# A static plan computed anew for a four-layer transformer kernel: another order, other banks and fewer identity products

### Which function is being tuned?

```python
# block 0: windowed self attention, top-16 cross attention, swiglu
x = x + gate * self_attn(mod(ln(x)))            # 16 heads of 16, windows of 128
x = x + gate * topk_cross_attn(mod(ln(x)), ctx) # softmax over the 16 largest of 64 scores
x = x + gate * ((silu(a) * b) @ w_m2 + b_m2)
# block 1: cross attention of ada-normed x on ada-normed ctx
# block 2: full self attention, cross attention on ln(ctx), gelu MLP (256 -> 1024 -> 256)
x = x + gate_a[:, None] * attn_out
x = x + c_attn_out
x = x + gate_m[:, None] * h
# block 3: as block 2, with ctx not normed
x = x + g_sa * x_sa
x = x + x_ca
x = x + g_ff * x_ff
```

### Which lines change?

The plan's model of time has a new term: VectorE stages of the kinds in TWO_PORTS are not started while a GpSimd instruction of the plan runs (they are put behind it, a stage of GpSimd being cut into as many steps as STEPS says), and a GpSimd part is not started until a running VectorE stage of that kind has ended. That is in the plan alone; no wait is added to the program. The tables AHEAD, AHEAD_ALONE and KEEP_BUSY are all replaced. So the order on each engine, the banks and the buffers change at every site. What is computed, the shape of each instruction and the number of all instructions but the identity products stay the same.

KEEP_BUSY asks for 133 identity products in place of 186. By site, before and after: self0 61 and 30, cross0 33 and 20, mlp0 13 and 6, cross1 6 and 5, self2 10 and 15, cross2 14 and 13, self3 13 and 16, cross3 19 and 16, mlp3 17 and 12.

The diff without the some 400 lines of each of the tables:

```diff
+TWO_PORTS = ("norm", "turn in mlp", "blocks 0", "context norm", "context keys", "up swiglu", "up gelu", "out mlp")
+STEPS = {"weights": 1, "bias gated": 2, "shift": 2, "stats": 2, "context stats": 2, "selectors": 8}
...
-AHEAD = {("bias", "self0", 0): -1286.5, ("bias", "self0", 1): -540.9, ("blocks", "self0", 0): 35.8,
...
+AHEAD = {("bias", "self0", 0): 448.1, ("bias", "self0", 1): 40.7, ("blocks", "self0", 0): -604.8,
...
-AHEAD_ALONE = {("blocks", "self0", 0, 1): 23.3, ("blocks", "self0", 1, 0): 5.1, ("blocks", "self0", 1, 1): 4.6,
...
+AHEAD_ALONE = {("bias", "self0", 0): 4, ("blocks", "self0", 0, 0): -10.9, ("blocks", "self0", 0, 1): 6.7,
...
-KEEP_BUSY = {("gate", "self0", 15): 1, ("gate", "self0", 2): 1, ("gate", "self0", 21): 2,
-             ("mod columns", "self0", "late", 0): 7, ("mod columns", "self0", "late", 2): 4,
-             ("mods", "self0", "late", 1): 10, ("out", "self0", 0, 1): 1, ("output", "self0", 0, 1): 2,
...
+KEEP_BUSY = {("gate", "self0", 2): 1, ("gate", "self0", 21): 1, ("k", "self0", 0): 7,
...
@@ -705,11 +711,13 @@
 
     def __init__(self):
         self.parts, self.needs, self.takes, self.leaves, self.table = {}, {}, {}, {}, {}
+        self.two_ports, self.steps = {}, {}
 
     def add(self, stage, cost, needs=(), takes=(), leaves=(), at_last=()):
 
         self.parts[stage] = COSTS[cost] if isinstance(cost, str) else cost
         self.table[stage] = TABLES.get(cost)
+        self.two_ports[stage], self.steps[stage] = cost in TWO_PORTS, STEPS.get(cost, 1)
@@ -752,6 +760,7 @@
         loaded, tiling = None, None
+        on_pool, on_vector = (0.0, 0.0, 1.0), 0.0
@@ -766,6 +775,10 @@
                 at = max(at, free_at.get(engine, 0.0))
+                if engine == "vector" and self.two_ports[part[0]] and on_pool[0] <= at < on_pool[1]:
+                    at = min(on_pool[1], on_pool[0] + on_pool[2] * math.ceil((at - on_pool[0]) / on_pool[2] - 1e-6))
+                if engine == "pool":
+                    at = max(at, on_vector)
                 if best is None or (at, -first[part]) < best[:2]:
                     best = (at, -first[part], part, engine)
@@ -788,6 +801,10 @@
+            if engine == "pool":
+                on_pool = (at, end, (end - at) / self.steps[part[0]])
+            if engine == "vector" and self.two_ports[part[0]]:
+                on_vector = end
```

More of the change, by code:

```diff
@@ L14 @@
+import math
 from contextlib import ExitStack
@@ L669 @@
-KEEP_BUSY = {("gate", "self0", 15): 1, ("gate", "self0", 2): 1, ("gate", "self0", 21): 2,
-             ("mod columns", "self0", "late", 0): 7, ("mod columns", "self0", "late", 2): 4,
-             ("mods", "self0", "late", 1): 10, ("out", "self0", 0, 1): 1, ("output", "self0", 0, 1): 2,
[13 rows of a table removed]
-             ("context turn", "cross2"): 1, ("output", "cross2", 0, 0): 2, ("probs", "cross2", 0, 0, 3): 2,
-             ("probs", "cross2", 1, 0, 0): 3, ("probs", "cross2", 1, 0, 1): 1, ("probs", "cross2", 1, 0, 2): 1,
-             ("split", "cross2", 1, 0): 1, ("values", "cross2", 1, 0, 1): 3, ("back", "self3", 0): 3,
-             ("core split", "self3", 0, 3): 1, ("core values", "self3", 0, 0, 0): 2,
-             ("gather", "self3", 0, "q", 2): 1, ("gather", "self3", 1, "k", 2): 2, ("raw core", "self3", 0, 0, 3): 1,
-             ("raw maxima", "self3", 0, 1, 3): 2, ("raw maxima", "self3", 0, 2, 2): 1, ("context turn", "cross3"): 1,
[4 rows of a table removed]
+AHEAD = {("bias", "self0", 0): 448.1, ("bias", "self0", 1): 40.7, ("blocks", "self0", 0): -604.8,
[4 rows of a table added]
+         ("load", "self0"): -246.6, ("load context", "self0"): -388.3, ("load mods", "self0", "early"): 28.6,
+         ("load mods", "self0", "late"): 127.8, ("load x", "self0", 0): -605.1, ("load x", "self0", 1): 963.9,
+         ("mod columns", "self0", "early"): -2894.3, ("mod columns", "self0", "late"): -31.1,
+         ("mods", "self0", "early"): -1935.9, ("mods", "self0", "late"): -86, ("norm", "self0", 0): 32.5,
[8 rows of a table added]
+         ("bias", "cross0", 1): -190.5, ("context keys", "cross0"): -25.1, ("context turn", "cross0"): -758.8,
+         ("context values", "cross0"): 19.7, ("exp", "cross0", 1): -161.2, ("gate weights", "cross0"): 239.4,
[16 rows of a table added]
+         ("context keys", "cross1"): 101.4, ("context norm", "cross1"): -377.2, ("context stats", "cross1"): -147.1,
+         ("context turn", "cross1"): -33.4, ("context values", "cross1"): 171, ("exp", "cross1", 0): 80,
[10 rows of a table added]
+         ("core scores", "self2", 1): -57.1, ("core split", "self2", 0): 7139.5, ("core split", "self2", 1): 1600.4,
+         ("core values", "self2", 0): -495.7, ("core values", "self2", 1): -193.4, ("gate weights", "self2"): -381.5,
+         ("gather", "self2", 0): -82.7, ("gather", "self2", 1): 15.7, ("k", "self2", 0): 53.5,
+         ("k", "self2", 1): -78.3, ("load", "self2"): -418.3, ("maxima", "self2", 0): 8.8,
+         ("maxima rows", "self2", 0): 2744.6, ("maxima rows", "self2", 1): 1556.8, ("norm", "self2", 0): 72,
+         ("norm", "self2", 1): 320.5, ("out", "self2", 0): -149.2, ("out", "self2", 1): 272.4,
+         ("q", "self2", 0): 1163.5, ("q", "self2", 1): -629.4, ("raw core", "self2", 0): 263.8,
+         ("raw core", "self2", 1): 57.2, ("raw maxima", "self2", 0): 513.2, ("raw maxima", "self2", 1): 1030.8,
[3 rows of a table added]
+         ("context keys", "cross2"): 25.3, ("context norm", "cross2"): -207.7, ("context stats", "cross2"): 0.8,
+         ("context turn", "cross2"): -459.7, ("exp", "cross2", 0): -81.5, ("exp", "cross2", 1): -384.6,
[14 rows of a table added]
+         ("core o4", "self3", 0): -61.4, ("core scores", "self3", 0): 768, ("core split", "self3", 0): -3,
+         ("core values", "self3", 0): -368.3, ("gate weights", "self3"): -13.1, ("gather", "self3", 0): -1546,
+         ("gather", "self3", 1): 17, ("k", "self3", 0): 9.1, ("k", "self3", 1): -420.8, ("load", "self3"): 7.2,
+         ("maxima", "self3", 0): -72.7, ("maxima rows", "self3", 0): 6535.1, ("norm", "self3", 0): 2.6,
+         ("norm", "self3", 1): 93.9, ("q", "self3", 0): 121.9, ("raw core", "self3", 0): 157.2,
+         ("raw maxima", "self3", 0): 312.2, ("stats", "self3", 0): 1.9, ("stats", "self3", 1): -265.2,
+         ("turn in", "self3", 0): -367.2, ("turn in", "self3", 1): -115.2, ("v", "self3", 0): -389,
+         ("v", "self3", 1): -1881.8, ("bias", "cross3", 0): -214.8, ("context keys", "cross3"): -1458.1,
+         ("context turn", "cross3"): 150.1, ("context values", "cross3"): -2434.2, ("exp", "cross3", 0): -731.5,
[8 rows of a table added]
@@ new lines @@
+AHEAD_ALONE = {("bias", "self0", 0): 4, ("blocks", "self0", 0, 0): -10.9, ("blocks", "self0", 0, 1): 6.7,
[7 rows of a table added]
+               ("load mods", "self0", "late", 0): 24.9, ("load mods", "self0", "late", 1): -52.5,
+               ("load mods", "self0", "late", 2): -8.3, ("load mods", "self0", "late", 3): -20.8,
+               ("load x", "self0", 0): 20.6, ("mod columns", "self0", "early", 0): 31.6,
+               ("mod columns", "self0", "early", 1): -32.2, ("mod columns", "self0", "late", 1): 4.8,
+               ("mod columns", "self0", "late", 3): 0.5, ("mods", "self0", "early", 1): 12.7,
+               ("mods", "self0", "late", 1): -75.9, ("mods", "self0", "late", 2): -1.7,
+               ("mods", "self0", "late", 3): -14, ("norm", "self0", 0, 1): 8.2, ("norm", "self0", 1, 0): 48.1,
[23 rows of a table added]
+               ("bias", "cross0", 1): -35.7, ("context keys", "cross0"): 4.7, ("context turn", "cross0"): 8.5,
+               ("context values", "cross0"): 18.8, ("exp", "cross0", 0, 0, 0): -7.2,
+               ("exp", "cross0", 0, 0, 1): -16.8, ("exp", "cross0", 0, 0, 2): -11.2, ("exp", "cross0", 1, 0, 0): 0.3,
+               ("exp", "cross0", 1, 0, 1): 37.1, ("exp", "cross0", 1, 0, 2): -19.7,
+               ("exp", "cross0", 1, 0, 3): -19.3, ("gate weights", "cross0"): 14.4, ("norm", "cross0", 0, 0): -2.7,
[41 rows of a table added]
+               ("weights", "mlp0", 5): 6.8, ("bias", "cross1", 0): -9.1, ("context keys", "cross1"): 34.5,
+               ("context norm", "cross1"): 9.1, ("context stats", "cross1"): 9.9, ("context turn", "cross1"): -1.1,
+               ("context values", "cross1"): 17.2, ("exp", "cross1", 0, 0, 1): -16.5,
[23 rows of a table added]
+               ("core scores", "self2", 0, 0, 2, 0): 13.4, ("core scores", "self2", 0, 0, 2, 1): -2.5,
+               ("core scores", "self2", 0, 0, 3, 0): 16.3, ("core scores", "self2", 0, 0, 3, 1): -1.1,
+               ("core scores", "self2", 0, 1, 0, 0): -24.1, ("core scores", "self2", 0, 1, 0, 1): 19.4,
+               ("core scores", "self2", 0, 1, 1, 0): 2.6, ("core scores", "self2", 0, 1, 1, 1): -38.7,
+               ("core scores", "self2", 0, 1, 2, 1): -46.7, ("core scores", "self2", 0, 1, 3, 0): -1.3,
+               ("core scores", "self2", 0, 2, 0, 0): 20.3, ("core scores", "self2", 0, 2, 0, 1): -4.5,
```

(107 more changed lines are left out.)

141 lines of the change are left out of this document (removed), and 514 rows, old and new, of tables (AHEAD, AHEAD_ALONE, KEEP_BUSY).

### What does the profiler show before the change?

How to read it: one execution, slowest core, us unless ns; L and a number is a source line. 1 busy time by engine, 2 the same in 40 slices (tenths; PEclk the granted TensorE clock), 3 DMA queues, 4 the chain that set the end, 5 groups by cost and what they waited for, 6 DMA issues and landing times. The chain is left out here.

```text
span 422.7 us, 9107 instructions; the slowest of 8 cores (412.8 to 422.7 us)
## 1 busy us (share of the span) xinstructions
PE 387.1 (92%) x3251; PEld 305.2 (72%) x3251; DVE 277.7 (66%) x929; ACT 240.3 (57%) x524; POOL 138.8 (33%) x186
## 2 busy tenths in 40 slices
PE   7999988878799999897999999899999989998896
PEld 6976757666698999686764455687998755446786
DVE  2335529899959797475499994657886596214464
ACT  1299965276355345486447777647633756662551
POOL 6201665685780422775000001033304142002030
PEclk9799989899999999999899999999999995599999
DMA  6994800300000300502100000030302300000000
GB/s 191 321 340 168 287 17 0 126 2 1 2 2 0 126 2 13 199 2 88 38 2 2 4 3 2 2 126 2 126 2 88 125 1 3 3 0 2 2 0 26
DMA packets 8880, 25.85 MB, mean 61 GB/s; under 512 B 930, under 2 KB 4484, under 8 KB 7556
## 3 DMA queue, kind: packets, MB, share of 16 engines
q1 hardware_dynamic: 8836, 25.27, 18.0%
HBM read 24.90 MB, written 0.26 MB: 60 GB/s over the span
## 5 line engine op out<-in xcount | busy, mean ns | idle before, releaser
L1885 DVE TENSOR_REDUCE nm<-pad 128x1 f32<-128x512 f32 x96 | 59.7, 682 | 6.7 <-PE pad L2234 6.5
L1925 PE MATMUL pad<-ident 128*128 128x128 f32 x360 | 58.8, 300 | 3.9 <-POOL ident L1335 1.7
L1400 POOL TENSOR_SCALAR rstd<-mv 128x1 f32<-128x1 f32 x36 | 8.6, 239 | 159.2 <-DVE mv L1728 157.9
L1633 ACT ACTIVATE pr<-pad 128x512 f32<-128x512 f32 x96 | 51.0, 597 | 13.9 <-PE pad L2256 11.3
L1925 PEld LDWEIGHTS pad<-ident 128*128 128x128 f32 x360 | 50.8, 207 | 10.6 <-issue 2.7
L1463 POOL TENSOR_TENSOR wL<-wM,wH 128x1024 fp32r<-128x1024 f32 x14 | 33.2, 2369 | 29.1 <-ACT wH L1611 29.1
L1831 DVE TENSOR_REDUCE mx<-pad 128x8 f32<-128x512 f32 (+1 forms) x36 | 23.6, 683 | 21.4 <-PE pad L2041 11.4
L1993 PE MATMUL pad<-hT,wA 128*128 128x256 f32 (+1 forms) x152 | 35.7, 384 | 1.7 <-ACT hT L1478 1.5
L2273 PE MATMUL pad<-pr,vp 128*32 128x256 f32 x384 | 33.5, 440 | 0.0
L1993 PEld LDWEIGHTS pad<-hT,wA 128*128 128x128 f32 x152 | 27.7, 197 | 6.4 <-ACT hT L1478 2.1
L1478 ACT ACTIVATE hT<-pad,modT 128x256 f32<-128x256 f32 (+1 forms) x32 | 16.0, 554 | 27.1 <-PE pad L1971 18.7
(11 more groups left out here) (154 smaller groups left out, 900.4 us busy)
## 6 DMA issues: line engine op xcount, KB each, us to landing
mod_late<-in_modulations SPq DMA_DIRECT2D x4, 1024.0 KB, 17.3
wM<-in_L_xcond_w_m SPq DMA_DIRECT2D x1, 2048.0 KB, 16.4
wM<-in_L_xcond_W_mlp SPq DMA_DIRECT2D x2, 1024.0 KB, 8.0
wM<-in_L_xcond_fc_w SPq DMA_DIRECT2D x2, 1024.0 KB, 7.9
mod_early<-in_modulations SPq DMA_DIRECT2D x1, 1792.0 KB, 12.5
wM<-in_L_xcond_w_m SPq DMA_DIRECT2D x1, 1024.0 KB, 18.1
wA<-in_L_xcond_w_qkv SPq DMA_DIRECT2D x1, 768.0 KB, 8.5
wA<-in_L_xcond_W_qkv SPq DMA_DIRECT2D x1, 768.0 KB, 4.3
```

Source lines behind the costliest of these rows:

```text
L1633: act.activation(pr[:, pr_slot[who], :], whole(bank_of[who]), ACT.Exp, scale=SCALE) \
L1885: dve.tensor_reduce(nm[:, n % 2, r, m:m + 1], whole(bank_of[what, si, u, g, r, m]), AX.X, ALU.max, negate=True).then_inc(vector.sem, vecto ...
L1925: mm(whole(bank)[:, 0:P], ident[:, :], ident[:, :], start=True, stop=True)
```

### What were the times without the change?

| | |
|---|---|
| time, median of 3 runs | 424.4 us |
| the profiled execution | 424.73 us |
| span of its slowest core | 422.7 us (cores 412.8 to 422.7) |
| PE busy | 387.1 us, 92% of the span |
| VectorE busy | 277.7 us, 66% |
| ScalarE busy | 240.3 us, 57% |
| GpSimd busy | 138.8 us, 33% |
| mean granted TensorE clock, by core | 0.947 to 0.969 |

### Faster or slower?

Run time went down by 4.6%.

The kernel after takes 404.93 us (median of 4 runs, 404.75 to 405.32) where the kernel before took 424.6: ratio 0.9541, 95% interval 0.9517 to 0.9566, or 19.7 us less. Executions in which one die ended over 1% later than the other at a lower clock, or that took over 1.5% more than the fastest of the same kernel, are left out of every time and mean here; two traces are of such an execution, that of experiment 1 and that of the last run of experiment 5.

What follows compares the result with a forecast made beforehand. TensorE was taken to set the time, busy 387.1 of 422.7 us. From 424.4 us, 4 for products and 3 for collisions came off and 1 for new waiting went back: 418.4, predicted as 418 us, between 409 and 429.

Steps and rivals of the forecast that it cites:

- nearly full: TensorE in the opening and near the end: busy 36.43 and 35.60 of 40 us, at granted clock 0.91 and 0.85.
- Products: 53 identity products removed, 44 from the two first sites: 17.3 us of TensorE work, a quarter in the way, 4 us gained.
- Collisions: VectorE and GpSimd collide less: some 10 us of excess on VectorE, perhaps a third delaying TensorE, 3 us gained.
- The way to the other side: First 80 us: fewer fillers lower the clock to 0.85 from 0.91, costing 5 us; 428 us with new idle time; slower: 0.25.

Runs made afterwards that it cites:

- experiment 1: The kernel before, order and banks frozen, with 6 identity products more at the gap of self3: 419.6 us beside 424.2, ratio 0.9858.
- experiment 5: The kernel before with two GpSimd waits added, removing two collisions: 413.5 and 417.7 us beside 421.8 and 425.1; last run, with 6 products in self3 too: 412.2 beside 423.5.

### Why was the prediction wrong, and in which step?

**Direction right, size far off.** Forecast was 418 us, between 409 and 429; measured 404.9. The forecast gain was 6 us, the real one 19.7.

**What made the gain.** The main cause is the granted clock. TensorE stood still at a few places, and most of these cost twice: the wait, and a stretch at half clock behind it. Stretches at half clock cost a core 14.8 us in the mean before and 2.9 after, counted as half their length. Two of these places, changed by hand in the kernel before, give 11.3 us of the 19.7 (412.2 us beside 423.5). The first is GpSimd's weight split running beside two normalizations of VectorE that TensorE waited for. With these two collisions alone taken away the kernel took about 8 us less, some 5 of them by the end of the second site, cross0, and some 2 in self3, which that change did not touch and which may be chance. The second is a gap of 1.42 us in self3, the last self attention, behind which the kernel before ran at half clock for 10 to 24 us on every core. Six identity products in this gap took 4.6 us off the median (6 by the ratio of 0.9858, interval 0.976 to 0.9955). A fall there costs a core 8.7 us: two cores of one execution took 58.9 and 50.2 us for self3, with and without it, and the kernel after takes 49.6.

The gap in self3 has the same origin as the other place. Just ahead of it VectorE did a mask product beside a piece of the weight split, in 1.87 us where it takes 0.29 in the median. This pair stands on all 8 cores before and on none after. No run took this collision away alone, and the kernel after has a wait there too, which its products fill.

The other 8 us or so are no clock. Span times mean clock, an estimate of the span at full clock, is 401.3 us in the kernel before, 401.3 with both places changed, and 393.2 in the kernel after. Without any product it is 388.2 us in the old order and 383.6 in the new one. So by this estimate 4.6 us are the order with its banks, and some 3.5 the products; no run splits the order further. In time the new order without products is 11 us faster than the old one (417.6 and 428.5 us), a figure that has part of the collisions in it, so it does not add to these.

**The step that failed: the clock was put down as a risk only.** The prediction's rows showed 0.85 for 360 to 400 us, and it called TensorE "nearly full" there. A slice that is full at 0.85 has time to give back. The page's row of the granted clock had two fives in a row there, two slices of 10.6 us at half speed, so some 10 us to be had in one place. The prediction priced the clock only as a loss to come from fewer fillers. What came was the reverse: fewer fillers, better placed, and a mean clock of 0.976 to 0.987 for 0.947 to 0.969. So the term that the sum lacked is the clock won back, 8.7 us on a core in self3 alone.

**Products: 4 us from 53 fewer, by count. The sum is near, the rule missed.** The prediction took 53 products at 0.33 us and a quarter of that as being in the way. The estimate above gives the products some 3.5 us of the span at full clock, near those 4, but the count has no price of its own. With the new numbers in the old order the kernel took 426.5 us (ratio 1.0004; about 10 us won in self3 and as much lost by the end of cross0), and with the old numbers in the new order 429.0, 24 us more than 404.9. A product is worth its place: with the 16 of self3 left out of the new kernel four cores took 56.1 us for this site in place of 49.6, and the time was 408.1 us. The 17.3 us of busy time was priced well (15.3 measured), but it says nothing of the end.

**Collisions: 10 us of excess, a third on the path, 3 us. Excess near, size of the effect missed.** The excess was 13.2 us and is still 9.2. What counts is which ones the next engine waits for. For two of the 14 TensorE had waited 4.1 us, and without them the kernel took 413.5 and 417.7 us beside 421.8 and 425.1, about 8 us less, with the clock they had taken down (0.90 in place of 0.96 from 50 to 80 us, in the mean over the cores). A third one stood ahead of the gap of 1.42 us in self3. An average share of the path was the wrong way to price them.

**The way to the other side** (with fewer fillers the clock falls in the first 80 us, 5 us) did not come. The 0.87 of the first 40 us, 0.91 before, has the same 6.8 us at half clock and a stretch at 0.81 on top, which the same opening lacked in another execution (0.91). From 50 to 80 us the clock is 1.00 on the slowest core where it had been 0.89.

### What carries over to other kernels?

Look for stretches of half clock before pricing anything else on a TensorE-bound kernel: find the stillness just ahead of each, name what TensorE waited for, and price the stretch by up to half its length (8.7 us for one of 20 us here). Fillers and collisions are then judged one by one, at the waits that TensorE has, never by their number or their sum. Fillers tuned for one order must be placed anew with the next order: the old list cost the new order 24 us.

### What did the runs show of the hardware?

- One stillness of 1.42 us (with TensorE busy 0.94 us of the 2 us around it) was followed by 10 to 24 us at half clock, on all 8 cores, although TensorE was busy without a break through most of it. With six products in it, 1.60 us of work, the clock stayed at 1.00 on three cores, fell for 3.4 to 6.8 us on three and for 20 us on two. Full occupation at the low clock did not bring the high one back for 20 us.
- Whether the clock falls at a marginal place differs between cores of one execution. With the filler in the old order TensorE had the same 0.47 us of stillness in 2 us on two cores; one kept 1.00, the other was at 0.50 for 20 us and 8.7 us later at the end of the site. In the new order without any product TensorE waited 1.96 to 2.01 us at this point on all 8 cores: three kept the full clock through the site, two were at half clock for 7 us and three for 20. The time is that of the unluckiest of 8 cores, so the filler that took a core from 59.4 to 50.2 us in self3 took only 4.6 us off the median.
- The cores also had stretches at 0.81, of 3.5 to 15 us, in the traces of the kernels before and after, and in seven of the eight other traces none. They came and went with no fall in TensorE's work: from 24 to 34 us it was busy 10.00 of 10.00 us at 0.81.
- A normalization of 0.41 us took 2.44 us beside a GpSimd instruction of 2.35 us: 2.03 us were lost of the 2.28 in which the two overlapped.
